# Where the weights of the eight experts stand, and how many slots the chosen blocks share

## The chip, the cores and the metric

The kernel runs on one core of a Trainium2 chip. The core has TensorE (PE) for matrix products, VectorE (DVE), ScalarE (ACT) and GpSimd (POOL) for the rest, and SyncE (SP), which here only issues transfers. The time is that of one execution on the device in microseconds, the median over runs. The profile is taken from one execution of its own.

## What is computed

Four transformer layers, each an attention over a context of 77 rows and a feed-forward part with routed experts, on an input of 2 x 512 rows of 128. The change lies in the feed-forward parts of layers 1, 2 and 3. Each of them has eight experts, of which every row uses two. Cut to what matters, from layer 3:

```python
logits = xf @ w_router
probs = jax.nn.softmax(logits, axis=-1)
topk_w, topk_idx = jax.lax.top_k(probs, TOP_K)
...
h = jnp.einsum('te,ieh->tih', xf, w1) + b1
h = jax.nn.gelu(h)
out = jnp.einsum('tih,ihe->tie', h, w2) + b2
out = jnp.sum(out * weights[..., None], axis=1)
```

## The kernel before

The kernel is written engine by engine, with semaphores between the engines; each engine runs its own list in order.

Rows are sorted by expert before the products. VectorE works out for each of a batch's 512 rows the two places it goes to (route_slots), GpSimd writes the rows there with indirect transfers into a buffer in device memory (dispatch), and SyncE reads them back as blocks of 128 rows (load_rows). A batch has 15 blocks (BLOCKS), a layer two batches, so 30 blocks (ALL). Block m of a batch belongs to expert m for m below 8 (E). The seven blocks from 8 to 14 (LATER) take what an expert has beyond 128 rows; their expert is known only at run time, and SyncE reads its number into a register (line 519) to address the weights.

For block n TensorE runs first(n) (line 1920, four products of 128 x 128 into the hidden layer) and second(n) (line 1929, four products back). In the trace each of these products is two rows, so that first or second is a group of eight. The order is first(0), first(1), second(0), first(2), second(1) and so on: first(n+1) stands ahead of second(n). Between them stand transposes of the block rows (rows_turn, line 1897, four blocks at a time) and products that prepare the next layer's attention: lines 1759 and 1764 (cross_scored), 1782 and 1788 (cross_vw). ScalarE applies the activation (line 988, or 985 in layer 2), VectorE copies the result out of PSUM (line 1530), and SyncE stores it to the row buffer (line 550). When a batch's blocks are stored, GpSimd gathers each row's two results (bring, line 689) and VectorE combines them. At four places of a stage VectorE does such a combine or a norm between two copies (the hooks of RETURN_AT).

The weights of one block are 128 x 1028 numbers, 514 KB. They go through a ring of six slots (RINGW, RING = 6). On SyncE's list the load of block n+6 (load_block, line 525) stands behind the store of block n, and waits until second(n) is done. So each of the 30 blocks has a load of its own, also when both batches use the same expert. The first six blocks of the next layer are loaded when the layer's last rows are gathered. load_rows for the second batch stands in the same list, at block 11 in layer 1 and at block 13 in layers 2 and 3 (ROWS_AT); a wait in it holds everything behind it. Layer 0 has sixteen experts and goes through the same ring, two experts to a step.

The small memsets pads(k) clear the tails of four score buffers for the attention of the next layer; they stand on GpSimd's list in the block stage of layer 1 and serve layers 2 and 3.

## Time and profile before

| | us |
|---|---|
| median of 3 runs | 797.68 (795.37 to 806.45) |
| the profiled execution | 798.55 |
| its span, from the first instruction to the last | 796.8 |
| block stage of layer 1 | 366 to 451 |
| block stage of layer 2 | 531 to 622 |
| block stage of layer 3 | 699 to 776 |

The limits of the three stages are read from the timeline of TensorE (first products of line 1920 to the last of line 1929). A row of a timeline has the start in us from the start of the span, the length, the engine, the line, the operation with what it writes and reads, the shapes and the number of instructions merged; in brackets stands how long the engine was idle before it, and what ended that. A q behind an engine's name means its sequencer, as for the issue of a transfer.

### The profile page before, as it was taken

How to read it: one execution, taken by the hardware profiler on the slowest of the kernel's cores; microseconds unless marked ns; L12 is line 12 of the kernel's file. 1: busy time of each engine (PE TensorE's matmuls, PEld its weight loads, DVE VectorE, ACT ScalarE, POOL GpSimd, SP SyncE). 2: the span in 40 equal slices, each digit the busy share in tenths (PEclk: the TensorE clock that was granted, in tenths of full speed). 3: DMA queues.
4: the chain of work that ended last, by engine and by line, in shares of the span. 5: the costliest groups of instructions: out<-in, count | busy, mean ns of one | idle time of the engine just before them, and what ended most of it. 6: DMA issues, size and time to landing. Idle time of an engine off the chain costs nothing.

```text
span 796.8 us, 12399 instructions
## 1 busy us (share of the span) xinstructions
PE 605.6 (76%) x4217; PEld 457.4 (57%) x4218; DVE 439.3 (55%) x1162; ACT 386.5 (49%) x1143; POOL 219.0 (27%) x277
## 2 busy tenths in 40 slices
PE   3061799576779999887979867799789669888790
PEld 2040389445542223226969746689779457788690
DVE  4968844577677777754403586754003478642131
ACT  4510065354403677675636647634224467465360
POOL 1013100122140000132363243463331324333213
PEclk9575699869895999999979989989889879899895
DMA  9200046000497000043877340017567140058671
GB/s 351 118 1 0 0 158 235 6 0 1 134 223 120 2 2 2 1 176 104 260 227 209 107 180 2 1 38 248 184 203 215 43 159 1 8 165 289 198 241 56
DMA packets 53732, 92.99 MB, mean 117 GB/s; under 512 B 5494, under 2 KB 37059, under 8 KB 53411
## 3 DMA queue, kind: packets, MB, share of 16 engines
q1 hardware_dynamic: 50598, 85.90, 33.9%
q0 software_dynamic: 3072, 6.30, 2.7%
q8 instruction: 34, 0.56, 0.3%
q14 instruction: 28, 0.23, 0.1%
HBM read 77.79 MB, written 16.78 MB: 119 GB/s over the span
## 4 chain that ended last, share of the span: by engine, by line
PE 49%; DVE 24%; POOL 7%; DMA 7%; issue 6%; ACT 6%; SPq 1%; POOLq 0%; DVEq 0%; ACTq 0%
PE PS L1920 7%; PE PS L1929 7%; PE PS L2202 4%; PE PS L1843 3%; PE PS L2164 3%; POOL rows L662 3%; PE PS L2192 3%; POOL BIG L689 3%; DVE MX L1603 2%; PE PS L1830 2%; DVE NTOP L1366 2%; DMA Y<-rows 2%; PE PS L2047 2%; PE PS L1726 2%; PE PS L1853 1%
## 5 line engine op out<-in xcount | busy, mean ns | idle before, releaser
L1530 DVE COPY YT<-PS 128x128 f32<-128x128 f32 x90 | 26.0, 292 | 164.8 <-PE PS L1929 154.3
L1920 PE MATMUL PS<-BIG,RINGW 128*128 128x128 f32 x720 | 100.6, 285 | 5.8 <-issue 4.7
L1929 PE MATMUL PS<-RINGW,BIG 128*128 128x128 f32 x720 | 99.0, 282 | 3.4 <-ACT BIG L988 2.5
L1920 PEld LDWEIGHTS PS<-BIG,RINGW 128*128 128x128 f32 x720 | 91.9, 200 | 10.1 <-issue 8.9
L1929 PEld LDWEIGHTS PS<-RINGW,BIG 128*128 128x128 f32 x720 | 91.0, 198 | 4.7 <-ACT BIG L988 3.4
L1603 DVE TENSOR_REDUCE MX<-PS 128x2 f32<-128x1024 f32 x64 | 78.5, 1226 | 24.5 <-PE PS L2164 22.4
L988 ACT ACTIVATE BIG<-PS,RINGW 128x128 f32<-128x128 f32 x240 | 68.4, 370 | 36.9 <-PE PS L1920 36.1
L689 POOL DMA_INDIRECT BIG<-rows,RG x48 | 47.3, 986 | 108.5 <-DMA rows<-YT 95.7
L662 POOL DMA_INDIRECT rows<-XH,RG x48 | 49.0, 1020 | 77.4 <-DVE RG L1483 64.8
L1843 PE MATMUL PS<-BIG 128*128 128x128 f32 x400 | 56.8, 294 | 7.5 <-DVE X L1684 3.5
L1843 PEld LDWEIGHTS PS<-BIG 128*128 128x128 f32 x400 | 52.7, 205 | 16.6 <-issue 15.0
L645 POOL TENSOR_TENSOR BIG<-BIG,REC 128x616 f32<-128x616 f32 x32 | 40.0, 1249 | 66.9 <-DVE REC L1376 66.9
L1830 PE MATMUL PS<-BIG,HTR 128*128 128x308 f32 x128 | 45.2, 484 | 6.3 <-ACT BIG L842 4.7
L1853 PE MATMUL PS<-Ct,BIG 128*128 128x128 f32 x200 | 33.5, 306 | 21.2 <-ACT BIG L851 21.1
L2192 PE MATMUL PS<-BIG 75*128 75x512 bf16 x128 | 44.4, 406 | 6.1 <-ACT YT L1044 1.7
L836 ACT ACTIVATE BIG<-BIG 128x308 f32<-128x308 f32 x40 | 18.4, 461 | 60.2 <-DVE BIG L1367 60.2
L2164 PE MATMUL PS<-BIG 72*128 72x512 bf16 x128 | 43.2, 429 | 5.7 <-DVE MX L1603 3.1
L1044 ACT ACTIVATE BIG<-PS 128x512 f32<-128x512 f32 x64 | 34.8, 595 | 15.0 <-PE PS L2192 14.3
L1853 PEld LDWEIGHTS PS<-Ct,BIG 128*128 128x128 f32 x200 | 26.7, 160 | 25.5 <-DVE BIG L1380 15.3
L851 ACT ACTIVATE BIG<-PS 128x384 f32<-128x384 f32 x80 | 30.8, 445 | 19.1 <-PE PS L1853 19.1
L842 ACT ACTIVATE BIG<-PS,NTOP 128x77 f32<-128x77 f32 x128 | 39.4, 323 | 0.0
L1366 DVE TENSOR_REDUCE NTOP<-PS 128x8 f32<-128x616 f32 x32 | 25.6, 798 | 21.9 <-PE PS L1830 21.5
(357 smaller groups left out, 1134.3 us busy)
## 6 DMA issues: line engine op xcount, KB each, us to landing
RINGW<-up SPq DMA_DIRECT2D x106, 514.0 KB, 4.7
rows<-YT SPq DMA_DIRECT2D x90, 64.0 KB
scratch<-RINGW SPq DMA_DIRECT2D x12, 384.0 KB, 4.6
Wt<-wpack SPq DMA_DIRECT2D x1, 2961.0 KB
BIG<-rows SPq DMA_DIRECT2D x6, 448.0 KB, 4.8
rows<-up SPq DMA_DIRECT2D x2, 1216.0 KB, 9.3
BIG<-scratch SPq DMA_DIRECT2D x2, 1024.0 KB
BIG<-scratch SPq DMA_DIRECT2D x2, 768.0 KB
```

What stands on the lines that cost most here:

```text
L662: nc.gpsimd.indirect_dma_start(rows[b], at, XH[:, HT * b + t, :], None).then_inc(sem(f"dispatched{b}"), 16)
L689: nc.gpsimd.indirect_dma_start(YG[k, b][:, t, i, :], None, rows[b], at).then_inc(sem(f"returned{b}"), 16)
L988: ins = nc.scalar.activation(HBLK[n % 2][:, ch, :], PS[:, 1 + n % 2, ch * P:(ch + 1) * P], func, bias=RINGW[:, ring_slot(base + n), 2 * F ...
L1366: st.do(v.tensor_reduce(ntop, raw, AX.X, ALU.max, negate=True))
L1603: v.tensor_reduce(MX[g % 2][:, 2 * (un % 2):2 * (un % 2) + 2, un // 2], PS[:, 2 * (i % 2):2 * (i % 2) + 2, :], AX.X, ALU.max, negate=True) ...
L1830: ins = mm(PS[:, 2 * (s % 2) + n, 0:4 * C], tile_of(HTR, b, j), keys, start=True, stop=True)
L1843: ins = mm(PS[:, 7, 0:D], x["pt"][u % 3][:, i * P:(i + 1) * P], x["vw"][:, t // HT, hh, i, :], start=(hh == 0 and i == 0), stop=(hh == per ...
L1853: ins = tp(PS[:, 4 + n, (i - 3 * n) * P:(i - 3 * n + 1) * P], x["sc"][u % 4][:, i * P:(i + 1) * P], ident)
L1920: ins = mm(PS[:, 1 + n % 2, ch * P:(ch + 1) * P], RINGW[:, ring_slot(base + n), ch * P:(ch + 1) * P], XT[g % 2][:, (i % 4) * P:(i % 4 + 1) ...
L1929: ins = mm(PS[:, 3 + n % 2, 0:D], HBLK[n % 2][:, ch, :], RINGW[:, ring_slot(base + n), F + ch * D:F + (ch + 1) * D], start=(ch == 0), stop ...
L2164: ins = mm(PS[:, 2 * (i % 2) + x, :], QS[0:72, h, q0:q0 + P], KS[0:72, h, cols(b)], start=True, stop=True)
L2192: mm(PS[:, 4 + idx % 2, :], KS[0:75, h, k0:k0 + P], QS[0:75, h, cols(b)], start=True, stop=True)\
```

## The change

RING becomes 7, and a block's weights are found by its place in the batch. Blocks 0 to 6 of both batches use the seven slots of RINGW, loaded once a layer; block 7 of both uses slot 0 of a new buffer, LATEW, loaded once a layer; blocks 8 to 14 share the other three slots of LATEW (CHOSEN = 3) and keep a load each, by register. LATEW lies over memory that the attentions use (values and scores), so the load of expert 7 waits for the attention's last product, pads(k) is done once a layer behind the last second(n), and one of the gathered-row buffers moves (YG_AT). The load of chosen block i+3 stands behind the store of block i; the load of expert 7 and the first three chosen loads stand around load_rows of the first batch.

```diff
@@ -27,7 +27,8 @@
 PAIRS = E0 // 2
 KEEP = 5
 EPS = 1e-5
-RING = 6
+RING = 7
+CHOSEN = 3
 UB = 5
 UW = UB * P
 UK = 8 * C
@@ -287,8 +288,33 @@
         XS1 = big_from(7000, P, BLOCKS * D).rearrange("p (n d) -> p n d", n=BLOCKS)
         XS2 = big_from(21504, P, LATER * D).rearrange("p (n d) -> p n d", n=LATER)
         PLACED = [ACC[:, 0:HT, :], ACC[:, HT:NT, :], Y[:, 0:HT, :], YT[:, N:2 * N].rearrange("p (e r) -> p e r", e=HT)]
-        YG_AT = {(1, 0): 9000, (1, 1): 10024, (2, 0): 19584, (2, 1): 8192, (3, 0): 3072, (3, 1): 4096}
+        YG_AT = {(1, 0): 9000, (1, 1): 10024, (2, 0): 0, (2, 1): 8192, (3, 0): 3072, (3, 1): 4096}
         YG = {kb: big_from(at, P, HT * 2 * D).rearrange("p (t i d) -> p t i d", t=HT, i=2) for kb, at in YG_AT.items()}
+
+        LATEW = big_from(17024, P, (1 + CHOSEN) * UPW).rearrange("p (n w) -> p n w", n=1 + CHOSEN)
+
+        def weights(n):
+
+            i, m = n % ALL, n % BLOCKS
+            if m < RING:
+                return RINGW[:, m, :]
+            return LATEW[:, 0 if m < E else 1 + chosen_of(i) % CHOSEN, :]
+
+        def chosen_of(i):
+
+            return LATER * (i // BLOCKS) + i % BLOCKS - E
+
+        def block_loaded(eng, n):
+
+            k, i, m = n // ALL + 1, n % ALL, n % BLOCKS
+            if m < RING:
+                eng.wait_ge(sem(f"expert_loaded{m}"), 16 * (len(range(m, E0, RING)) + k))
+            elif m < E:
+                eng.wait_ge(sem("late_loaded"), 16 * k)
+            else:
+                d = chosen_of(i)
+                each = len(range(d % CHOSEN, B * LATER, CHOSEN))
+                eng.wait_ge(sem(f"chosen_loaded{d % CHOSEN}"), 16 * ((k - 1) * each + d // CHOSEN + 1))
 
         def rows_in(k, lo, hi):
 
@@ -373,10 +399,6 @@
             before = BLOCKS * ((g - 1) // 4) + group_of(g - 1).start
             return max(before, first - 4) + (k == 1 and g == 4)
 
-        def ring_slot(n):
-
-            return (E0 + n) % RING
-
         def tiles(bank):
             return PS[:, bank, :].rearrange("p (t d) -> p t d", t=HT)
 
@@ -507,22 +531,19 @@
                         sp.wait_ge(sem(f"spilled1_{which}"), 16 * 3)
                         stack(1, which, every, "stacked_second")
 
-            def load_block(n):
-
-                k, b, i = n // ALL + 1, n % ALL // BLOCKS, n % BLOCKS
-                if i < E:
-                    src = up[E * (k - 1) + i]
-                else:
-                    if i == E:
-                        sp.wait_ge(sem("experts_known"), route(k, b) + 1)
-                    chosen = ROUTE[b].expert_int[0:1, i - E:i - E + 1]
-                    src = up[sp.value_load(chosen, min_val=0, max_val=E - 1) + E * (k - 1)]
-                if n >= RING:
-                    sp.wait_ge(sem("block_out"), n - RING + 1)
-                else:
-                    sp.wait_ge(sem("expert_used"), E0)
-                r = E0 + n
-                sp.dma_start(RINGW[:, r % RING, :], src).then_inc(sem(f"expert_loaded{r % RING}"), 16)
+            def load_expert(k, m):
+
+                to = sem(f"expert_loaded{m}") if m < RING else sem("late_loaded")
+                sp.dma_start(weights(ALL * (k - 1) + m), up[E * (k - 1) + m]).then_inc(to, 16)
+
+            def load_chosen(k, d):
+
+                b, m = d // LATER, d % LATER
+                if m == 0:
+                    sp.wait_ge(sem("experts_known"), route(k, b) + 1)
+                chosen = ROUTE[b].expert_int[0:1, m:m + 1]
+                src = up[sp.value_load(chosen, min_val=0, max_val=E - 1) + E * (k - 1)]
+                sp.dma_start(weights(ALL * (k - 1) + BLOCKS * b + E + m), src).then_inc(sem(f"chosen_loaded{d % CHOSEN}"), 16)
 
             def load_rows(k, b):
 
@@ -537,10 +558,18 @@
                     src = rows[b][lo * P:hi * P, :].rearrange("(n p) d -> p n d", p=P)
                     sp.dma_start(rows_in(k, lo, hi), src).then_inc(sem(f"rows_loaded{b}_{n}"), 16)
 
-            for n in range(RING):
-                load_block(n)
+            sp.wait_ge(sem("expert_used"), E0)
+            for m in range(RING):
+                load_expert(1, m)
             for k in (1, 2, 3):
+                if k == 1:
+                    sp.wait_ge(sem("pv_done"), 32)
+                else:
+                    sp.wait_ge(sem("x_pv_done"), UNITS0[k] + 2 * NT)
+                load_expert(k, RING)
                 load_rows(k, 0)
+                for d in range(CHOSEN):
+                    load_chosen(k, d)
                 for i in range(ALL):
                     n = ALL * (k - 1) + i
                     if i == ROWS_AT[k]:
@@ -548,12 +577,13 @@
                     sp.wait_ge(sem("block_copied"), n + 1)
                     b, m = i // BLOCKS, i % BLOCKS
                     sp.dma_start(rows[b][m * P:(m + 1) * P, :], YS[n % 4]).then_inc(sem(f"block_stored{n % 4}"), 16)
-                    if i + RING < ALL:
-                        load_block(n + RING)
+                    if m >= E and chosen_of(i) + CHOSEN < B * LATER:
+                        load_chosen(k, chosen_of(i) + CHOSEN)
                 if k < 3:
+                    sp.wait_ge(sem("block_out"), ALL * k)
                     sp.wait_ge(sem("returned1"), 16 * 2 * HT * k)
-                    for n in range(ALL * k, ALL * k + RING):
-                        load_block(n)
+                    for m in range(RING):
+                        load_expert(k + 1, m)
             for b in range(B):
                 sp.wait_ge(sem("x_final"), b + 1)
                 sp.dma_start(out[:, half(b), :], X[:, half(b), :]).then_inc(sem("stored"), 16)
@@ -633,6 +663,9 @@
                 x = CROSS[k]
                 if k == 1:
                     ln(1, True)
+                else:
+                    pool.wait_ge(sem("block_out"), ALL * (k - 1))
+                    pads(k)
                 for u in range(NT * heads // 8):
                     if k > 1 and u == 0:
                         stored(k - 1, 1)
@@ -730,7 +763,6 @@
             cross_clear(2)
             dispatch_second(1)
             cross_setup(2, 16, 1)
-            pads(2)
             stored(1, 0)
             bring(1, 0)
             for n in range(2):
@@ -986,7 +1018,7 @@
                     else:
                         for ch in range(FC):
                             ins = nc.scalar.activation(HBLK[n % 2][:, ch, :], PS[:, 1 + n % 2, ch * P:(ch + 1) * P], func,
-                                                       bias=RINGW[:, ring_slot(base + n), 2 * F + ch:2 * F + ch + 1])
+                                                       bias=weights(base + n)[:, 2 * F + ch:2 * F + ch + 1])
                     ins.then_inc(sem("block_gelu"), 1)
                     for g in range(1, 8):
                         if n - 1 == turn_at(k, g):
@@ -1806,7 +1838,7 @@
                     query(0)
                     pe.wait_ge(sem("x_q_ready"), 1)
                 pe.wait_ge(sem("x_vw_ready"), VW0[k] + B * per)
-                pe.wait_ge(sem("pads_ready"), min(k, 2))
+                pe.wait_ge(sem("pads_ready"), k)
                 for s in range(units + 5):
                     if s < units:
                         t, hh = s // per, s % per
@@ -1909,7 +1941,7 @@
                 def first(n):
                     b, i = n // BLOCKS, n % BLOCKS
                     g = 4 * b + i // 4
-                    expert_ready(pe, E0 + base + n)
+                    block_loaded(pe, base + n)
                     if k > 1 and n < 2:
                         pe.wait_ge(sem("half_ready"), k - 1)
                     else:
@@ -1917,7 +1949,7 @@
                     if base + n >= 2:
                         pe.wait_ge(sem("block_gelu"), base + n - 1)
                     for ch in range(FC):
-                        ins = mm(PS[:, 1 + n % 2, ch * P:(ch + 1) * P], RINGW[:, ring_slot(base + n), ch * P:(ch + 1) * P],
+                        ins = mm(PS[:, 1 + n % 2, ch * P:(ch + 1) * P], weights(base + n)[:, ch * P:(ch + 1) * P],
                                  XT[g % 2][:, (i % 4) * P:(i % 4 + 1) * P], start=True, stop=True)
                     ins.then_inc(sem("block_hidden"), 1)
 
@@ -1927,7 +1959,7 @@
                         pe.wait_ge(sem("block_copied"), base + n - 1)
                     for ch in range(FC):
                         ins = mm(PS[:, 3 + n % 2, 0:D], HBLK[n % 2][:, ch, :],
-                                 RINGW[:, ring_slot(base + n), F + ch * D:F + (ch + 1) * D], start=(ch == 0), stop=(ch == FC - 1))
+                                 weights(base + n)[:, F + ch * D:F + (ch + 1) * D], start=(ch == 0), stop=(ch == FC - 1))
                     ins.then_inc(sem("block_out"), 1)
 
                 if k == 1:
```

The diff also puts five semaphores of layer 0 into one (l0_products); it changes neither an instruction nor an order there. TensorE, ScalarE and VectorE have the same instructions in the same order as before, with other waits and addresses. GpSimd has the four memsets of pads at another place and once more. SyncE's list changes.

SyncE at the start of the block stage of layer 2, before. The rows are the transfers of load_rows, the store of block 0, the load of block 6 by its number, then store, load, store, and the first register load, block 8's (TENSOR_LOAD and ISA read the register):

```order
L538 DMA Y<-rows 128x4x128 [waits dispatched0]
L538 DMA BIG<-rows 128x7x128
L550 DMA rows<-YT 128x128 [waits block_copied]
L525 DMA RINGW<-up 128x1028 [waits block_out]
L550 DMA rows<-YT 128x128 [waits block_copied]
L525 DMA RINGW<-up 128x1028 [waits block_out]
L550 DMA rows<-YT 128x128 [waits block_copied]
L519 TENSOR_LOAD RG [waits experts_known]
L519 ISA x2
L525 ISA [waits block_out]
L525 DMA RINGW<-up 128x1028
```

Before, every store is followed by one load, six blocks ahead.

The same place now: the load of expert 7, load_rows, and the first of three register loads (blocks 8, 9 and 10) that stand one behind the other:

```order
L537 DMA BIG<-up 128x1028 [waits x_pv_done]
L559 DMA Y<-rows 128x4x128 [waits dispatched0]
L559 DMA BIG<-rows 128x7x128
L545 TENSOR_LOAD RG [waits experts_known]
L545 ISA x2
L546 ISA
L546 DMA BIG<-up 128x1028
```

And what follows those three loads there: the stores of blocks 0 to 8 without a load between them, and behind the store of block 8 the load of block 11:

```order
L579 DMA rows<-YT 128x128 [waits block_copied] x9
L545 TENSOR_LOAD RG
L545 ISA x2
L546 ISA
L546 DMA BIG<-up 128x1028
```

So the first three register loads have moved ahead of the first store, and the later ones stand three blocks ahead of their use.

SyncE in layer 1 around load_rows of the second batch, before, from the load of block 16, which stands behind the store of block 10, to that of block 17:

```order
L525 DMA RINGW<-up 128x1028 [waits block_out]
L538 DMA BIG<-rows 128x4x128 [waits rows_turned,scores,dispatched1]
L538 DMA BIG<-rows 128x4x128
L538 DMA BIG<-rows 128x7x128
L550 DMA rows<-YT 128x128 [waits block_copied]
L525 DMA RINGW<-up 128x1028 [waits block_out]
```

The same place now, from the load of block 13, behind the store of block 10, to that of block 14:

```order
L546 DMA BIG<-up 128x1028
L559 DMA BIG<-rows 128x4x128 [waits rows_turned,scores,dispatched1]
L559 DMA BIG<-rows 128x4x128
L559 DMA BIG<-rows 128x7x128
L579 DMA rows<-YT 128x128 [waits block_copied]
L545 TENSOR_LOAD RG
L545 ISA x2
L546 ISA
L546 DMA BIG<-up 128x1028
```

The load behind the waiting load_rows was that of block 17, of the second batch; now it is that of block 14, of the first.

## Rows read from the trace of the kernel before

**Rows 1.** The page: part 4, the chain by line, and part 6, loads of weights.

```profile
PE PS L1920 7%; PE PS L1929 7%; PE PS L2202 4%; PE PS L1843 3%; PE PS L2164 3%; POOL rows L662 3%; PE PS L2192 3%; POOL BIG L689 3%; DVE MX L1603 2%; PE PS L1830 2%; DVE NTOP L1366 2%; DMA Y<-rows 2%; PE PS L2047 2%; PE PS L1726 2%; PE PS L1853 1%
...
RINGW<-up SPq DMA_DIRECT2D x106, 514.0 KB, 4.7
```

**Rows 2.** Timeline of layer 2's second batch: second(21), copies 21 and 23, first(26), first(29).

```profile
604.90 1.06 PE L1929 MATMUL PS<-RINGW,BIG 128*128 128x128 f32 x8
...
606.00 0.29 DVE L1530 COPY YT<-PS 128x128 f32<-128x128 f32 x1 [3.28 <-PE PS L1929]
...
607.40 0.35 SPq L525 DMA_DIRECT2D RINGW<-up  x1
...
611.36 0.29 DVE L1530 COPY YT<-PS 128x128 f32<-128x128 f32 x1 [0.68 <-PE PS L1929]
...
613.27 1.06 PE L1920 MATMUL PS<-BIG,RINGW 128*128 128x128 f32 x8
...
619.07 1.06 PE L1920 MATMUL PS<-BIG,RINGW 128*128 128x128 f32 x8
```

**Rows 3.** Transfers issued from 607 to 608 us: KB each, us to landing.

```profile
RINGW<-up SPq DMA_DIRECT2D x1, 514.0 KB, 3.6
```

**Rows 4.** Timeline of layer 1: copies 7 and 8, first(11), load_rows, transposes, copy 23, first(26), first(29).

```profile
390.34 0.49 DVE L1530 COPY YT<-PS 128x128 f32<-128x128 f32 x2
...
392.43 1.05 PE L1920 MATMUL PS<-BIG,RINGW 128*128 128x128 f32 x8
...
402.51 1.48 SPq L538 DMA_DIRECT2D BIG<-rows  x3
...
405.12 0.66 PE L1897 MATMUL PS<-Ct,BIG 128*128 128x128 f32 x4 [3.67 <-DMA BIG<-rows]
...
440.19 0.29 DVE L1530 COPY YT<-PS 128x128 f32<-128x128 f32 x1
...
440.70 1.06 PE L1920 MATMUL PS<-BIG,RINGW 128*128 128x128 f32 x8
...
447.61 1.06 PE L1920 MATMUL PS<-BIG,RINGW 128*128 128x128 f32 x8
```

**Rows 5.** Timeline of layer 3: copy 8, first(11), copy 23, first(26), first(29).

```profile
723.60 0.29 DVE L1530 COPY YT<-PS 128x128 f32<-128x128 f32 x1 [1.49 <-PE PS L1929]
...
726.51 1.16 PE L1920 MATMUL PS<-BIG,RINGW 128*128 128x128 f32 x8 [0.40 <-DMA RINGW<-up]
...
765.55 0.29 DVE L1530 COPY YT<-PS 128x128 f32<-128x128 f32 x1 [1.50 <-PE PS L1929]
...
767.46 1.06 PE L1920 MATMUL PS<-BIG,RINGW 128*128 128x128 f32 x8
...
772.82 1.06 PE L1920 MATMUL PS<-BIG,RINGW 128*128 128x128 f32 x8
```

**Rows 6.** Chain of waits in layer 3 (start, us, what): transfers from issue to landing.

```profile
721.60 4.86 DMA RINGW<-up
...
734.72 7.00 DMA Y<-rows
```

**Rows 7.** Windows in layer 1: length, TensorE busy, granted clock, DMA share and GB/s.

```profile
406.00:410.00 4.00, 3.49 (x16) 0.50 1.03 286
...
414.00:418.00 4.00, 4.00 (x24) 0.75 0.25 90
```

**Rows 8.** Timeline, single waits: layer 0, layer 1's start and memsets, attention 2, layer 2.

```profile
119.62 2.25 PE L2068 MATMUL PS<-YT,RINGW 128*128 128x64 f32 x16 [0.32 <-DMA RINGW<-up]
...
365.41 0.66 PE L1897 MATMUL PS<-Ct,BIG 128*128 128x128 f32 x4 [0.44 <-DMA BIG<-rows]
...
408.18 0.27 POOL L654 MEMSET BIG<- 128x24 f32 x4
...
466.64 2.32 DVE L1509 SCALAR_TENSOR_TENSOR ACC<-BIG,RG,ACC 128x128 f32<-128x128 f32 x8 [1.13 <-DMA BIG<-rows,RG]
...
565.98 2.45 PE L1764 MATMUL PS<-BIG,Wt 64*128 64x154 f32 x12 [4.24 <-POOL BIG L627]
```

29 lines of the change are left out of this document (15 added, 14 removed).

## The prediction

> **What bounds the kernel now.** I read the page first, then the chain of waits in the three block stages (366 to 451, 531 to 622 and 699 to 776 us), then the timelines of TensorE, VectorE and SyncE there. No engine is busy all the way; in the block stages the chain runs mostly through lines 1920 and 1929, first(n) and second(n), one after the other on TensorE; over the whole span they are its two largest entries, 7% each [rows 1]. The program issues 106 loads of 514 KB, with a median of 4.7 us from issue to landing [rows 1]. That is long beside a block: a half (first or second) takes 0.895 us, since the rows of first(26) and first(29) of layer 3, six halves apart, stand 5.36 us apart [rows 5]. What the reader should see is that the loads are nevertheless hidden: the ring of six issues the load of block n+6 once block n is copied, so eight halves, 7.2 us, lie between second(n) and first(n+6). Once, for the load issued at 721.60, that was too little, by 0.40 us at 726.51 [rows 5, 6].
>
> **The new lead.** The change removes 24 of 90 loads of layers 1 to 3 (30 to 22 a layer), but the 42 that read an expert from a register stay, and share three slots instead of six. The load of block i+3 is issued after block i is copied. Blocks 8 to 10 of a batch are loaded early; blocks 11 to 14 (26 to 29 in the second batch) are not. TensorE's order is second(i), first(i+2), second(i+1), first(i+3): two halves, 1.8 us, are all that covers the load.
>
> What it needs can be read off one block. In layer 2 second(21) starts at 604.90, its copy at 606.00, and the register load of SyncE leaves at 607.40: 1.10 and 1.40 us, the store and the register reads of line 519 included [rows 2]. A load with no other in flight lands in 3.6 us [rows 3]; with others in flight it took 4.86, and TensorE went on 0.05 us later [rows 5, 6]. So from the copy it is 1.40 + 3.6 + 0.05 = 5.05 us, and from the start of second(i) 6.15 us, where the order of the program gives three halves, 2.7 us. I take 3.6, because fewer loads are in flight; 4.86 is the other end. The Trainium skill, in DMA: Bandwidth & Descriptors, section Anatomy of one DMA, fits a transfer as about 2.0 us plus its bytes over 436 GB/s, an estimate of 3.2 us for 514 KB. The trace says 3.6; by the page each late load would cost 0.4 us less, and with nine of them in the sum the whole would be near 836.
>
> **Second batches.** first(26) waits for the copy of block 23 plus 5.05.
> - Layer 1: 440.19 + 5.05 = 445.2 against 440.70, late by 4.5 [rows 4].
> - Layer 2: 611.36 + 5.05 = 616.4 against 613.27, late by 3.1 [rows 2].
> - Layer 3: 765.55 + 5.05 = 770.6 against 767.46, late by 3.1 [rows 5].
>
> Together 10.7. Then the ring turns once more: first(29) cannot start before second(26) + 6.15, and second(26) stands three halves behind first(26), so 2.7 + 6.15 = 8.8 us between the two, plus what else stands there (1.1 of line 1782 in layer 1, 0.4 of a transpose in layer 2). Before it was 6.9, 5.8 and 5.4 [rows 2, 4, 5]. Added: 3.0, 3.5 and 3.5, together 10.0. Nothing behind it absorbs this: block 29's copy, store and gather end the layer.
>
> **The granted clock.** After the wait of 3.67 us at 405.12 the granted clock was 0.50, the level of 1.2 GHz, from 406 to 410, and still 0.75 in the mean from 414 to 418 [rows 4, 7]. The new waits of 3.1 to 4.5 us are close to it. If the three halves behind each run at that level, they and the pieces between take twice as long: 2.7 + 1.1, 2.7 + 0.4 and 2.7, together 9.6. I count it; without it the second batches cost 20.7, with it 30.3.
>
> **First batches.**
> - Layer 1. Blocks 7 and 8 are copied as a pair at 390.34; from the second, at about 390.6, first(11) is at 395.6 instead of 392.43. Block 14's load stands behind block 11's store, and that behind load_rows(1,1), whose wait ends at 402.51 and whose three issues take 1.48 [rows 4]. So it leaves at about 405.1 and lands behind the rows, in 4.86 to 7.0 us (a load, and a transfer that stood behind loads, [rows 6]), at 410.0 to 412.1. With first(14) and second(13) the transposes of 405.12 move to 411.8 or 413.9: +6.7 to +8.8. Before, TensorE ran at 1.2 GHz behind them for 8 us or more [rows 7]; if it doesn't after, the half of that, 4.4 at most, comes back, so +2.3 is the low end. I take 6.7.
> - Layer 2. TensorE waits 4.24 us for GpSimd's masks until 565.98 [rows 8], and first(11) is late ahead of that: hidden. What stays is the register read (1.40 less the 0.7 of store and plain load) ahead of the rows' load: +0.7.
> - Layer 3. first(11) goes to 723.60 + 5.05 = 728.65 against 726.51; first(13) to second(10) + 6.15 = 735.7; so the rows of the second batch, issued at 734.72 before, leave at 739.5. They took 7.0 behind loads [rows 6] and 2.6 in layer 1 (402.51 to 405.12, [rows 4]), giving +4.8 or +0.4; with halves at 1.2 GHz +8.0 or +3.6. I take 4.
>
> **The rest.** Expert 7's load now stands ahead of the rows of layer 1, and TensorE already waits 0.44 there [rows 8]: +0.5, between 0 and 1.3 (4.86 less 3.6). The memsets of pads(2), 0.27 us [rows 8], move to the start of the cross stage, and layer 3 gets its own. TensorE waits for them at its first unit, but VectorE waits 1.13 us there for the gathered rows anyway [rows 8]: nothing, or 0.5 if that cover goes. The seventh slot also serves layer 0, where one matmul group waited 0.32 on the ring [rows 8]: −0.4, between −1 and 0. In layers 2 and 3 the three register loads now precede the first store, so VectorE's fifth copy, which waits for that store, could be late: 0 to 1.5 each; I take 0. The renamed semaphores of layer 0 add no instruction.
>
> **Sum.** 30.3 + 6.7 + 0.7 + 4 + 0.5 − 0.4 = 41.8 us on the profiled execution's 798.55 gives 840.4. That execution was 0.9 above the median of the runs, so I say **839 us**.
>
> **Rivals.**
> - *The waits come, but TensorE stays at 2.4 GHz.* Then 20.7 + 2.3 + 0.7 + 0.4 + 0 − 0.4 = 23.7: 822. For it: the first wait is split by other pieces in places, and shorter than 3.67 in two layers. Against it: 0.50 after 3.67 us [rows 4, 7].
> - *The loads are hidden, and the change pays.* It needs a landing soon after the issue: 6.15 must fall to 2.7, so 514 KB in about 0.2 us, or TensorE held up elsewhere by 3.5 us at each place. Then the relief counts: rows in layer 3 at 2.6 instead of 7.0 and the 0.40 at 726.51, giving 798.6 − 4.8 = 794, not slower. The waits of TensorE in the first batches (4.24 and 3.67) speak for it there; in the second batches no such wait stands. The Trainium skill's Trainium Kernel Development and Optimization, section Best Practices, advises double buffering to overlap DMA with compute; by that three slots would do and the time would be that of this rival. The rows of one block bear it out only in layer 2's first batch.
> - *The queue clogs.* Landings of 4.86 (9 late loads, 1.26 each, +11), or the fifth copy late by 3: 851 to 855.
>
> **How the numbers follow.** Chances: the forecast 0.55 (830 to 848), clock kept 0.25 (822), hidden 0.08 (794), clogged 0.12 (851 and up). The range leaves out the hidden case and most of the clogged one: 818 to 852. A difference of 2%, 16 us, is about what a measurement of this kernel can tell from none. All cases but the hidden one lie above 814: slower 0.92, same 0.06, faster 0.02.
>
> **What would show it.** In the trace after: waits of first(n)'s matmuls, line 1952, on transfers from up, of 3 to 5 us, at blocks 11 and 26, and again at 14 or 28 and 29; 24 loads fewer; the granted clock at 0.50 behind these waits; register loads leaving 1.4 us after the copy. I am wrong if first(26) follows second(24) without a wait, if loads land in under 2 us, or if the clock stays at 1.00 behind the waits.

## The result and the profile after

| | median us | range, runs | ratio to the kernel before |
|---|---|---|---|
| before | 800.39 | 794.54 to 806.45, 10 | |
| after | 841.28 | 835.88 to 851.76, 10 | 1.0514, 95% interval 1.0463 to 1.0565 |

The change makes the kernel about 41 us slower, 5.1%. The profiled execution that came with these runs (854.21 us) was a disturbed one, longer already in layer 0, so the rows of after are read from a second profile of the same kernel, of 844.30 us with a span of 842.2 (run after_again below). The page of after:

```profile
span 842.2 us, 12379 instructions
...
L1952 PE MATMUL PS<-BIG 128*128 128x128 f32 x384 | 59.3, 303 | 33.7 <-DMA BIG<-up 33.7
...
BIG<-up SPq DMA_DIRECT2D x45, 514.0 KB, 3.7
RINGW<-up SPq DMA_DIRECT2D x37, 514.0 KB, 5.9
```

Line 1952 is first(n) with weights from LATEW. Ahead of its products TensorE stood idle for 33.7 us, all of it on loads from up. 82 loads are left of the 106 of [rows 1], and those into LATEW land in 3.7 us in the median: about as fast as the single load of [rows 3], 3.6. The 5.9 of RINGW comes from loads issued seven in a row ahead of a layer, on which no first(n) waits. The late loads became fewer and not slower; they became late.

The timeline of TensorE in after shows where. Line 1929 is rows_turn, line 1952 first(n); a group of 8 is one block, the groups of 16 are first(0) and first(1).

```profile
370.95 1.11 PE L1929 MATMUL PS<-Ct,BIG 128*128 128x128 f32 x4 [2.29 <-DMA BIG<-rows]
...
401.68 2.07 PE L1952 MATMUL PS<-BIG 128*128 128x128 f32 x8 [3.34 <-DMA BIG<-up]
...
416.92 1.16 PE L1952 MATMUL PS<-BIG 128*128 128x128 f32 x8 [3.48 <-DMA BIG<-up]
...
421.36 2.05 PE L1952 MATMUL PS<-BIG,RINGW 128*128 128x128 f32 x8 [0.73 <-issue]
...
457.31 2.07 PE L1952 MATMUL PS<-BIG 128*128 128x128 f32 x8 [4.44 <-DMA BIG<-up]
...
469.72 1.16 PE L1952 MATMUL PS<-BIG 128*128 128x128 f32 x8 [1.26 <-DMA BIG<-up]
...
552.06 1.95 PE L1952 MATMUL PS<-BIG,RINGW 128*128 128x128 f32 x16
...
638.56 1.16 PE L1952 MATMUL PS<-BIG 128*128 128x128 f32 x8 [3.02 <-DMA BIG<-up]
...
646.32 1.77 PE L1952 MATMUL PS<-BIG 128*128 128x128 f32 x8 [1.84 <-DMA BIG<-up]
...
649.59 1.30 PE L1952 MATMUL PS<-BIG 128*128 128x128 f32 x8
...
730.33 1.95 PE L1952 MATMUL PS<-BIG,RINGW 128*128 128x128 f32 x16
...
806.97 1.98 PE L1952 MATMUL PS<-BIG 128*128 128x128 f32 x8 [2.96 <-DMA BIG<-up]
...
815.80 1.16 PE L1952 MATMUL PS<-BIG 128*128 128x128 f32 x8 [3.22 <-DMA BIG<-up]
...
818.14 1.16 PE L1952 MATMUL PS<-BIG 128*128 128x128 f32 x8 [0.29 <-DMA BIG<-up]
```

The rows at 401.68 and 416.92 are first(11) and first(14) of layer 1, that at 421.36 first(15); 457.31, 638.56 and 806.97 are first(26) of the three layers, 646.32 and 815.80 first(28) of layers 2 and 3, and 469.72, 649.59 and 818.14 first(29). The waits stand at blocks that the prediction named. To set the stages beside those before, three more rows of the timeline before are needed, first(0) and first(1) of layers 1 to 3:

```profile
366.85 2.02 PE L1920 MATMUL PS<-BIG,RINGW 128*128 128x128 f32 x16 [0.78 <-ACT BIG L973]
...
531.65 1.95 PE L1920 MATMUL PS<-BIG,RINGW 128*128 128x128 f32 x16
...
699.59 1.95 PE L1920 MATMUL PS<-BIG,RINGW 128*128 128x128 f32 x16
```

Counted from first(0), first(26) of layer 1 came at 73.85 before (440.70 − 366.85, [rows 4]) and at 84.47 after: 10.6 later, of which the last 4.44 are the wait in its own row, so 6.2 come from the first batch. From first(26) to first(29) it took 6.91 before and 12.41 after: 5.5 more. The same for the other layers:

| us longer than before | layer 1 | layer 2 | layer 3 | sum |
|---|---|---|---|---|
| first batch (first(26) late, less its wait) | 6.2 | 1.9 | 5.8 | 13.9 |
| wait of first(26) | 4.4 | 3.0 | 3.0 | 10.4 |
| first(26) to first(29) | 5.5 | 5.2 | 5.8 | 16.5 |

Together 40.8 of the 45.4 us between the two spans. Layer 1's first(0) is 6.0 later, and the rest, −1.4, lies in the attentions between the stages. So the time went where the blocks are, and most of it to the second batches.

The clock is in the windows of after (length, busy time of PE, PEld, DVE, ACT, POOL, the granted clock, DMA share, GB/s), during and behind the wait of first(26) in layer 1:

```profile
453.00:457.20 4.20, 0.00 (x0) 0.00 (x0) 1.31 (x5) 0.15 (x1) 0.58 (x1) 0.80 0.69 176
457.30:462.00 4.70, 4.70 (x22) 4.70 (x23) 0.82 (x2) 1.14 (x4) 0.00 (x0) 0.50 0.23 91
```

TensorE does nothing for the length of the wait, and runs the 4.7 us behind it at 0.50, the level of 1.2 GHz. A first(n) takes 2.07 us there instead of the 1.06 of [rows 2].

### The profile page after: what moved, and what is told of

The parts are those of the page before. It is cut to its first block, busy times and chain, and to the rows that moved or that the text cites. A ratio compares the mean times of both kernels' runs of the same rounds, so it can differ in the third digit from the quotient of the medians.

```text
span 852.1 us, 12379 instructions
## 1 busy us (share of the span) xinstructions
PE 629.6 (74%) x4217; PEld 477.2 (56%) x4218; DVE 438.9 (52%) x1162; ACT 386.3 (45%) x1143; POOL 218.6 (26%) x281
## 3 DMA queue, kind: packets, MB, share of 16 engines
q1 hardware_dynamic: 47142, 73.27, 27.5%
## 4 chain that ended last, share of the span: by engine, by line
PE 42%; DVE 22%; DMA 11%; POOL 8%; issue 7%; ACT 6%; SPq 2%; POOLq 0%; DVEq 0%; ACTq 0%
PE PS L1952 6%; PE PS L1961 6%; POOL rows L695 4%; DMA BIG<-up 4%; PE PS L2234 3%; PE PS L1875 3%; DVE MX L1635 3%; PE PS L2196 3%; POOL BIG L722 2%; PE PS L2224 2%; PE PS L2100 2%; DMA rows<-YT 2%; PE PS L1862 1%; PE PS L2079 1%; PE PS L1885 1%
## 5 line engine op out<-in xcount | busy, mean ns | idle before, releaser
L1952 PE MATMUL PS<-BIG 128*128 128x128 f32 x384 | 59.2, 303 | 40.4 <-DMA BIG<-up 40.4
L1952 PEld LDWEIGHTS PS<-BIG 128*128 128x128 f32 x384 | 52.2, 211 | 44.7 <-DMA BIG<-up 44.1
L1020 ACT ACTIVATE BIG<-PS,BIG 128x128 f32<-128x128 f32 x128 | 36.5, 368 | 63.0 <-PE PS L1952 62.6
L1875 PE MATMUL PS<-BIG 128*128 128x128 f32 x400 | 57.0, 294 | 7.4 <-DVE X L1716 3.6
L1875 PEld LDWEIGHTS PS<-BIG 128*128 128x128 f32 x400 | 53.0, 206 | 16.7 <-issue 15.3
L1961 PE MATMUL PS<-BIG 128*128 128x128 f32 x384 | 60.7, 311 | 1.5 <-DVE YT L1562 1.1
L1961 PEld LDWEIGHTS PS<-BIG 128*128 128x128 f32 x384 | 56.7, 227 | 1.8 <-issue 1.3
L1952 PE MATMUL PS<-BIG,RINGW 128*128 128x128 f32 x336 | 48.2, 291 | 5.0 <-issue 4.2
L1952 PEld LDWEIGHTS PS<-BIG,RINGW 128*128 128x128 f32 x336 | 44.1, 205 | 7.9 <-issue 7.7
L2196 PE MATMUL PS<-BIG 72*128 72x512 bf16 x128 | 41.3, 412 | 8.2 <-DVE MX L1635 5.8
L1961 PE MATMUL PS<-RINGW,BIG 128*128 128x128 f32 x336 | 44.7, 276 | 2.1 <-ACT BIG L1020 1.5
L1961 PEld LDWEIGHTS PS<-RINGW,BIG 128*128 128x128 f32 x336 | 40.9, 192 | 2.6 <-ACT BIG L1020 1.8
```

The costliest lines, as they stand in the source:

```text
L1020: ins = nc.scalar.activation(HBLK[n % 2][:, ch, :], PS[:, 1 + n % 2, ch * P:(ch + 1) * P], func, bias=weights(base + n)[:, 2 * F + ch:2 * ...
L1875: ins = mm(PS[:, 7, 0:D], x["pt"][u % 3][:, i * P:(i + 1) * P], x["vw"][:, t // HT, hh, i, :], start=(hh == 0 and i == 0), stop=(hh == per ...
L1952: ins = mm(PS[:, 1 + n % 2, ch * P:(ch + 1) * P], weights(base + n)[:, ch * P:(ch + 1) * P], XT[g % 2][:, (i % 4) * P:(i % 4 + 1) * P], st ...
L1961: ins = mm(PS[:, 3 + n % 2, 0:D], HBLK[n % 2][:, ch, :], weights(base + n)[:, F + ch * D:F + (ch + 1) * D], start=(ch == 0), stop=(ch == F ...
L2196: ins = mm(PS[:, 2 * (i % 2) + x, :], QS[0:72, h, q0:q0 + P], KS[0:72, h, cols(b)], start=True, stop=True)
```

## The experiments

The theory is that a load issued behind block i for block i+3 has too little lead, and that the waits it leaves bring the low clock with them. The main rival is that other parts of the change cost the time: the seventh slot, expert 7's load ahead of the rows, moved buffers, more loads ahead of the first stores. All ratios are to the kernel before, timed on the same chip.

**short: the short lead alone, in the kernel before.**

```diff
-                    if i + RING < ALL:
+                    if i + RING < ALL and (i + RING) % BLOCKS < 11:
                         load_block(n + RING)
+                    if i + 3 < ALL and (i + 3) % BLOCKS >= 11:
+                        load_block(n + 3)
```

> The kernel before, with its ring of six and its 106 loads, and one edit: the loads of blocks 11 to 14 of each batch stand behind the store of block n-3 instead of n-6. No weight stays on chip. Theory (the lead alone makes the loss, and what stays on chip neither gives nor costs much): as the changed kernel, 836 to 848. Rival (the loss comes from the other edits): 797 to 806, as before. If the lead costs 41 and the 24 loads fewer were worth something, it ends above the changed kernel by that.

Measured: 845.95 us, ratio 1.0634 (1.0550 to 1.0719). Its timeline has first(26) of layer 1 with the wait that after has:

```profile
452.34 2.08 PE L1922 MATMUL PS<-BIG,RINGW 128*128 128x128 f32 x8 [4.38 <-DMA RINGW<-up]
```

Nothing stays on chip here, all 106 loads are made, no buffer moves, and the loss is all there. It is 1.2 points above the ratio of after, with intervals that touch (1.0565 and 1.0550): what stays on chip, the 24 loads fewer among it, may be worth something like that or nothing (the second measurement of after, 1.0571, is only 0.6 points below short), and nothing near what the lead costs.

**freed: the lead given back in the second batches of the change.** Blocks 26 to 29 (FREED is 10, the number of the first of them among the chosen) take resident slots that are free by then.

```diff
+            if m >= E and chosen_of(i) >= FREED:
+                return RINGW[:, chosen_of(i) - FREED, :]
...
-                    if m >= E and chosen_of(i) + CHOSEN < B * LATER:
+                    if m >= E and chosen_of(i) + CHOSEN < FREED:
                         load_chosen(k, chosen_of(i) + CHOSEN)
+                    if 17 <= i < 17 + B * LATER - FREED:
+                        load_chosen(k, FREED + i - 17)
```

> The last four chosen blocks of the second batch (26 to 29) no longer share the three slots: their experts are loaded into the resident slots of experts 0 to 3, which no block uses any more once blocks 15 to 18 are done, and the loads stand behind the stores of blocks 17 to 20, nine halves and more ahead. The number of loads and all else stays as in the changed kernel. Theory (the short lead of three slots costs the time): the waits of first(26), first(28) and first(29) on transfers go in all three layers, and with them the second halves of the sum, about 30 us: 841 falls to about 811 (808 to 816). Rival (the other edits cost it: seventh slot, expert 7 ahead of the rows, moved buffers): no change, 838 to 844. Rival (another wait stands right behind): the transfers' waits go but less than half of the 30 us returns, 826 or more.

Measured: 820.34 us, ratio 1.0223 (1.0099 to 1.0348), so about 23 us of the 30 (by the two intervals, 9 to 37). On the 800.39 of the result the ratio makes 818, a little above the 808 to 816 that I expected. The timeline of layer 1, first(25) and first(26):

```profile
458.50 1.06 PE L1962 MATMUL PS<-BIG 128*128 128x128 f32 x8
...
460.29 1.06 PE L1962 MATMUL PS<-BIG,RINGW 128*128 128x128 f32 x8
```

They stand 1.79 us apart, with no wait, and from first(26) to first(29) it takes 6.91, 5.79 and 5.36 us in the three layers: to 0.01 us what it took before (6.91, 5.80, 5.36). The second batches' loss is gone to the last piece. The 7 us between 23 and 30 lie inside these intervals, so nothing has to explain them. What is left of the loss lies in the first batches, which wait as in after and vary: up to first(25) they are 16.1 us longer than before in this kernel's profiled execution, the longest of its four runs, and 13.4 in that of after.

**early: the same slots, loads issued sooner.** The second piece stands in load_chosen, between the register read and the load.

```diff
+                    if m >= E and chosen_of(i) + CHOSEN < B * LATER:
+                        load_chosen(k, chosen_of(i) + CHOSEN, n)
                     sp.wait_ge(sem("block_copied"), n + 1)
...
+                if behind is not None:
+                    sp.wait_ge(sem("block_out"), behind + 1)
```

> The late loads of the changed kernel are issued sooner: SyncE reads the register ahead, waits for second(i) alone instead of for the copy, and issues the load before block i's store. From the start of second(i) to the restart of TensorE the prediction counts 1.10 + 1.40 + 3.6 + 0.05 = 6.15 us; with the issue right behind the end of second(i), about 1.0, it is 1.0 + 3.6 + 0.05 = 4.65: 1.5 less for each turn of the ring. Theory (the whole way from the block to the landing is the price): two turns in each second batch, three in the first batch of layer 1, one or two in that of layer 3, 10 to 11 turns of 1.5, so 12 to 17 us: 841 falls to 824 to 829. Rival (a transfer's landing is set by the queue and not by its issue): loads leave 1.5 us sooner and land when they landed before, 838 to 844.

Measured: 820.09 us, ratio 1.0331 (1.0234 to 1.0428), 15 us less than after. The place to look at is block 23 of layer 1: second(23), the load for block 26, the copy of block 23, first(26). In after the copy and the load read so (timelines of VectorE and SyncE):

```profile
452.18 0.29 DVE L1562 COPY YT<-PS 128x128 f32<-128x128 f32 x1
...
453.56 0.34 SPq L546 DMA_DIRECT2D BIG<-up  x1
```

and with the early issue:

```profile
442.26 1.06 PE L1963 MATMUL PS<-BIG 128*128 128x128 f32 x8
...
443.49 0.34 SPq L548 DMA_DIRECT2D BIG<-up  x1
...
445.87 0.29 DVE L1564 COPY YT<-PS 128x128 f32<-128x128 f32 x1
...
447.88 1.16 PE L1954 MATMUL PS<-BIG 128*128 128x128 f32 x8 [1.33 <-DMA BIG<-up]
```

In after second(23) started at 448.58; the copy came 3.6 us behind it, since VectorE was in a combine, and the load 1.38 behind the copy. Here the load leaves 1.23 after the start of second(23), 2.4 ahead of the copy, and the wait falls from 4.44 to 1.33. So what the change pays for is the whole way from the product to the landing: VectorE's list, the store, the register read and the transfer.

**dummy and fill_all: the loads and waits stay, TensorE doesn't idle.** Ahead of a late first(n) it repeats that block's products with other weights, into the bank that first(n) then overwrites; dummy in the second batches and at one block of layer 1, fill_all at nearly every late block.

```diff
+                    for ch in range(FC * fill):
+                        mm(PS[:, 1 + n % 2, ch % FC * P:(ch % FC + 1) * P], weights(base)[:, ch % FC * P:(ch % FC + 1) * P],
+                           XT[g % 2][:, (i % 4) * P:(i % 4 + 1) * P], start=True, stop=True)
+                    if fill:
+                        block_loaded(pe, base + n)
```

> In place of idling, TensorE repeats products whose results are overwritten, ahead of its wait for the late load: 3 groups of four before first(14) of layer 1, in the second batches 4, 3 and 2 groups before first(26) of layers 1, 2 and 3, and 1 or 2 before first(27), first(28) and first(29). The loads and their waits stay. In the changed kernel's trace 9 halves behind these waits run at the level of 1.2 GHz, 0.97 us longer each, 12 pieces with the attention products between them. Theory (the waits make the clock fall and the low clock is a price of its own): 5 to 11 us return, 841 falls to 830 to 836. Rival (the clock falls for another reason, or what it costs is hidden in the next wait): 840 to 845, the fillers that overrun a landing costing up to 0.9 each.

Measured: 836.82 us, ratio 1.0541 (1.0442 to 1.0639). No gain that the time shows: the ratio is that of the rival. In its trace the second batches are shorter, from first(25) to first(29) 24.1 us over before instead of the 27.5 of after, but in the first batch of layer 3, where it has no fillers, the clock fell behind a wait and stayed low over the batch's end:

```profile
763.16 1.16 PE L1960 MATMUL PS<-BIG 128*128 128x128 f32 x8 [3.12 <-DMA BIG<-up]
...
768.98 2.05 PE L1960 MATMUL PS<-BIG,RINGW 128*128 128x128 f32 x8 [0.73 <-issue]
```

It left the question open, and fill_all asked it again with fillers in both batches:

> The changed kernel, with TensorE repeating products whose results are overwritten ahead of nearly every wait for a late load in both batches (two to four groups of four, 0.9 us each, at the first of a batch and one to three at the others). Loads stay. Theory (the waits make the clock fall, and this is a price of its own): after has 22 halves at 1.2 GHz in the three block stages where before has 10, some 9 us more; 5 to 9 of them return, ratio 1.040 to 1.045 instead of 1.051. Rival (what the clock gives back is lost in the next wait, since the landing sets the time): ratio 1.050 or more.

Measured: 825.99 us, ratio 1.0305 (1.0219 to 1.0391). 17 us less than after, about twice what I expected. The timeline of layer 1, the fillers (line 1956) ahead of first(26) and what follows, and the window behind the wait:

```profile
445.33 3.74 PE L1956 MATMUL PS<-BIG,RINGW 128*128 128x128 f32 x32
...
449.81 1.16 PE L1961 MATMUL PS<-BIG 128*128 128x128 f32 x8 [0.74 <-DMA BIG<-up]
```

```profile
449.80:454.50 4.70, 4.69 (x42) 4.69 (x43) 0.89 (x2) 2.50 (x9) 0.00 (x0) 1.00 0.38 123
```

The load still ends the wait, but TensorE goes on at 1.00: 42 pieces in 4.7 us, where after had 22. Counted from first(0) to first(29), the stages are 7.3, 6.3 and 5.0 us shorter than in after. Of these 18.7 us, 16.1 lie ahead of first(25) and 2.7 between first(26) and first(29). In the second batches little returns, as the rival had it: the landing sets the time there, and first(29) starts 0.9, 0.4 and 0.5 us behind the landing of its load, so the fillers ahead of it overran. In the first batches more returns than I counted, since the products between the halves and the halves that the kernel before also runs at 1.2 GHz come back as well (9 halves there take over 1.4 us, in fill_all 5). The 16.1 is not the clock's alone: up to first(25) the first batches of after are 13.4 us longer than before in one execution and 9.3 in the other.

**short4: one block more of lead, in the kernel before.**

```diff
-                    if i + 3 < ALL and (i + 3) % BLOCKS >= 11:
-                        load_block(n + 3)
+                    if i + 4 < ALL and (i + 4) % BLOCKS >= 11:
+                        load_block(n + 4)
```

> The kernel before, with the loads of blocks 11 to 14 of each batch behind the store of block n-4: one block more of lead than where it cost 45 us or so. From the start of second(i) to first(i+4) the order has five halves, 4.5 us, and other products in places, against the 6.15 that a register load needs. Theory (only what the lead lacks is paid, once a batch): first(26) late by 0.3, 0 and 1.4 in layers 1 to 3, first(11) of layer 1 late by 2.9 but followed by a wait for rows that takes it up, the rest hidden: 0 to 5 us on the time before, ratio 1.000 to 1.006. Rival (a load behind a block's store costs whatever the lead, by its register read and the queue): half or more of the 45, ratio 1.03 or more.

Measured: 810.56 us, ratio 1.0129 (1.0065 to 1.0193). Most of the 50 us that short lost is back with one block, so it is the lead and not the register read; but 10 us stay where I expected 5 at most. Layer 3, first(26) to first(29), the loads for blocks 26, 28 and 29, and VectorE between the copies of blocks 23 and 24:

```profile
774.60 0.35 SPq L525 DMA_DIRECT2D RINGW<-up  x1
...
775.20 2.31 DVE L1511 SCALAR_TENSOR_TENSOR ACC<-BIG,RG,ACC 128x128 f32<-128x128 f32 x8
...
778.23 1.16 PE L1922 MATMUL PS<-BIG,RINGW 128*128 128x128 f32 x8 [1.16 <-DMA RINGW<-up]
...
778.33 0.29 DVE L1532 COPY YT<-PS 128x128 f32<-128x128 f32 x1
...
780.07 0.36 SPq L525 DMA_DIRECT2D RINGW<-up  x1
...
780.51 1.16 PE L1922 MATMUL PS<-BIG,RINGW 128*128 128x128 f32 x8 [0.23 <-DMA RINGW<-up]
...
781.73 0.35 SPq L525 DMA_DIRECT2D RINGW<-up  x1
...
784.12 1.16 PE L1922 MATMUL PS<-BIG,RINGW 128*128 128x128 f32 x8 [1.55 <-DMA RINGW<-up]
...
786.82 1.16 PE L1922 MATMUL PS<-BIG,RINGW 128*128 128x128 f32 x8 [0.65 <-DMA RINGW<-up]
```

The first wait is 1.16 for an expected 1.4. I had said that it is paid once; it is paid four times, with two reasons to be seen in these rows. Block 24's copy comes at 778.33, behind VectorE's combine (layer 3 has one such place, layers 1 and 2 have four and three), so the load for block 28 leaves at 780.07 and first(28) waits. And loads that overlap take longer: the first took 3.6 us to TensorE's restart (774.60 to 778.23), the last, with the one of 780.07 still under way, 5.1 (781.73 to 786.82).

**spread and best: the change with no short lead.** Blocks 11 to 14 go into the slots of experts 3 to 6, which are read again for the second batch; 26 loads a layer.

```diff
+SLOT = {3: 3, 4: 4, 5: 5, 6: 6, 10: 0, 11: 1, 12: 2, 13: 3}
...
+                    if 3 <= i < 7:
+                        load_chosen(k, i)
+                    if 11 <= i < 15:
+                        load_expert(k, i - E)
+                    if 15 <= i < 22:
+                        load_chosen(k, LATER + i - BLOCKS)
```

> The changed kernel with no load at a short lead. Chosen blocks 11 to 14 of the first batch go into the slots of experts 3 to 6, behind the stores of blocks 3 to 6, eight blocks ahead; experts 3 to 6 are read again behind the stores of blocks 11 to 14, seven blocks ahead of their use; the second batch's chosen blocks go into the three slots behind the stores of blocks 15 to 17 and into the slots of experts 0 to 3 behind those of blocks 18 to 21. 26 loads a layer instead of 30 before and 22 after. Theory (the short lead is the whole loss): both batches' waits on transfers from up go, 41 us return, and the ratio to the kernel before is 0.99 to 1.005. Rival (expert 7 ahead of the rows, the seventh slot, three register loads ahead of the first stores, moved buffers cost something of their own): these stay, and the ratio is 1.01 or more; the traces so far have 1.7 us for the first of these and 0.7 each in layers 2 and 3 for the third.

Measured: 796.57 us, ratio 0.9940 (0.9903 to 0.9977). On its page first(n), line 1962, has no wait for a load left:

```profile
L1962 PE MATMUL PS<-BIG,RINGW 128*128 128x128 f32 x528 | 77.0, 294 | 5.2 <-issue 4.4
```

The row of the groups from LATEW has none either. All that the change lost returns, and perhaps a little more (the interval lies under 1, the difference is under 1%). The seventh slot, the load of expert 7 ahead of the rows, the moved buffers and the three early register loads are all still in this kernel, so the main rival is answered: together they cost nothing that the time shows. best adds two moves in SyncE's list:

```diff
-                load_expert(k, RING)
+                if k > 1:
+                    load_expert(k, RING)
                 load_rows(k, 0)
-                for d in range(CHOSEN):
-                    load_chosen(k, d)
+                if k == 1:
+                    load_expert(k, RING)
...
-                    if 3 <= i < 7:
+                    if i < 7:
```

> As spread, and two more edits: in layer 1 the load of expert 7 stands behind the rows of the first batch instead of ahead of them, and the first three register loads of a layer stand behind the stores of blocks 0 to 2 instead of ahead of them. Theory: TensorE's wait for the first rows in layer 1 falls back from 2.0 to 2.4 us to 0.4 to 0.7, and VectorE's wait on a store at its sixth copy goes: 2 to 3 us less than spread. Rival (these waits are hidden or return elsewhere): as spread within 1 us.

Measured: 792.90 us, ratio 0.9929 (0.9889 to 0.9969). Against spread that is 0.1 points, which these intervals can't tell from nothing, as the rival had it; the 2 to 3 us are not shown by the time. In the trace the wait for layer 1's first rows is 0.91 us, between the 2.29 of after and the 0.44 of [rows 8].

**best_fill: the clock in what both kernels share.** Fillers ahead of the waits for GpSimd's masks and for the second batch's rows in layers 2 and 3, which stand in the kernel before as well. At both places another wait moves ahead of the fillers.

```diff
+            def filler(bank, groups):
+                for ch in range(FC * groups):
+                    mm(PS[:, bank, ch % FC * P:(ch % FC + 1) * P], ident,
+                       ident, start=True, stop=True)
...
+                    if k == 3:
+                        filler(6, 4)
                     pe.wait_ge(sem("x_kv_masked"), (k - 1) + 1)
...
+                    if g == 4 and k > 1:
+                        filler(0, {2: 3, 3: 4}[k])
                     if at.start in (0, 4, 8):
```

> As best, with filler products whose results are overwritten ahead of three waits that this kernel shares with the kernel before: four groups of four products (3.6 us at 2.4 GHz) ahead of the wait for GpSimd's masks in layer 2 (4.20 us), three ahead of the second batch's rows in layer 2 (2.47 us), four ahead of those in layer 3 (3.92 us). Nothing else moves. In the trace of best 9 halves behind these waits are long (1.48 to 2.07 us instead of 1.06), 7.7 us in sum, and the products of lines 1807 and 2008 between them with them. Theory (a wait of some us makes the clock fall, whoever is waited for): 6 to 9 us less than best, ratio 0.982 to 0.986. Rival (what comes back is lost to the next wait on rows or masks, or the fillers overrun): 0.990 to 0.996.

Measured: 788.80 us, ratio 0.9830 (0.9781 to 0.9879), the fastest of all. In best, the row of first(12) in layer 2, which stands behind the masks' wait, and the window there:

```profile
569.14 2.07 PE L1963 MATMUL PS<-BIG,RINGW 128*128 128x128 f32 x8
```

```profile
566.00:571.00 5.00, 4.32 (x20) 4.01 (x21) 0.00 (x0) 1.01 (x2) 0.62 (x2) 0.58 0.00 0
```

and in best_fill, the fillers (line 1793), the products of the masks' wait and first(12), again with the window:

```profile
562.90 3.74 PE L1793 MATMUL PS<-Ct 128*128 128x128 f32 x32
567.26 1.42 PE L1815 MATMUL PS<-BIG,Wt 64*128 64x154 f32 x12 [0.62 <-POOL BIG L668]
568.61 1.16 PE L1973 MATMUL PS<-BIG,RINGW 128*128 128x128 f32 x8
```

```profile
565.00:570.00 5.00, 4.38 (x39) 4.02 (x38) 0.00 (x0) 1.20 (x3) 2.20 (x6) 1.00 0.00 0
```

GpSimd ends the wait in both (4.20 us in best); the granted clock is 0.58 in the mean of the one window and 1.00 in the other.

**after_again: the change once more.**

> The changed kernel once more, for a profile beside the experiments of the same session. Its profiled execution reached layer 1's first block 14.1 us later than the kernel before, though nothing of the change but the seventh slot in layer 0 and expert 7's load (1.6 us) stands ahead of it. Theory (the other 12 us are that execution's own, not the change's): first(0) of layer 1 at 368 to 374, as in the traces of the experiments that share this part (371.15 and 371.32), and the block stages longer than before by 40 us together. Rival (the change costs time in layer 0 or the first attention): first(0) at 378 or later again.

Measured: 846.41 us, ratio 1.0571 (1.0497 to 1.0645). first(0) of layer 1 is at 372.84, so most of the delay ahead of the first block was that one execution's own. 6.0 us to the 366.85 before remain. 1.85 of them are the wait for rows (2.29 less 0.44). The other 4 lie in layer 0 and the first attention, and I did not settle them: short4, which has none of the change, reached first(0) at 372.61, so executions differ by as much. In the nine traces with the change it stands at 371.1 to 381.0, in the three without at 366.9, 367.4 and 372.6, so a cost of some us there is not excluded.

## Why the prediction was right, and where its steps were off

839 us were predicted, 841.28 measured, for the reason given: late loads, above all in the second batches. The nearness of the two numbers is in part luck, since terms that were too large and too small cancel.

- *The way of a load (5.05 us behind the copy, 6.15 behind the start of second(i)).* Right. The waits of first(26) were to be 4.5, 3.1 and 3.1; they are 4.44, 3.02 and 2.96. The register load of after leaves 1.38 after the copy (452.18 to 453.56) for 1.40, and TensorE restarts 3.75 us later (457.31) for 3.65. On the second turn first(29) starts 6.12, 6.17 and 6.62 us behind second(26) (463.60, 643.42 and 811.52) for 6.15. By the fit of the Trainium skill (DMA: Bandwidth & Descriptors, section Anatomy of one DMA) 514 KB are estimated at 3.2 us. The Trainium skill gives that fit for transfers issued by GpSimd, which the prediction left out. The loads here are issued by SyncE, and their median into LATEW is 3.7.
- *Second turn of the ring and low clock, first(26) to first(29).* Predicted 6.8, 6.6 and 6.2, measured 5.5, 5.2 and 5.8. The mis-sized term is the clock: I let all three halves and the pieces between run at 1.2 GHz. From first(26) to second(26) it takes 6.3, 4.9 and 4.6 us, against 3.8, 3.1 and 2.7 in my count at 2.4 GHz: 6.1 for the clock instead of 9.6. In layer 1 the pieces run at 1.2 GHz up to 462.0, in layer 2 first(26) still takes 1.16 and only later halves are longer (first(28) 1.77). The sum went by first(29) alone; in layers 2 and 3 the longer wait of the second turn is that of first(28) (1.84 and 3.22).
- *The clock as a whole.* The rival "TensorE stays at 2.4 GHz" was put at 822, 17 us under the forecast. fill_all is nearest to that rival: 1.0305 times 800.39 is 825. But the totals agree by luck. The rival takes 9.6 off the second batches and 8.0 off the first (6.7 to 2.3 in layer 1, 4 to 0.4 in layer 3); fill_all got back 2.7 from first(26) to first(29), some 4.5 without what its fillers overran, and 16.1 ahead of first(25), part of which the kernel before pays too.
- *First batches.* Layer 1: 6.7 predicted, 6.2 measured, but by another wait than I named. I had the load of block 14 held by load_rows until 405.1. In after load_rows (line 559) finds its waits over and leaves right behind the load of block 13; the load of block 14 waits for block 11's copy, which is late since the groups behind first(11)'s wait ran at 1.2 GHz. SyncE and VectorE in layer 1 of after, load_rows, the copy and the load:

```profile
407.33 1.48 SPq L559 DMA_DIRECT2D BIG<-rows  x3
...
411.21 0.29 DVE L1562 COPY YT<-PS 128x128 f32<-128x128 f32 x1 [5.42 <-PE PS L1961]
...
412.60 0.35 SPq L546 DMA_DIRECT2D BIG<-up  x1
```

  So that number was luck. Layer 2: 0.7 against 1.9. Layer 3: 4 against 5.8; the rows left 6.2 later than before, for 4.8, and landed in 4.2, between the 2.6 and the 7.0 that I weighed, and first(16) ran at 1.2 GHz (2.08), which in before only first(15) does. These are the terms that vary most between executions (in layer 3, at first(17), 5.7 us later than before in after and 9.4 in dummy, which up to there has the same products).
- *Expert 7 ahead of the rows.* 0.5 predicted, at most 1.3; measured 1.85, outside the bounds. I had it slow the rows' read. It holds up what that read waits for. GpSimd's last scatter and SyncE's issues in layer 1, before and after:

```profile
360.62 0.96 POOL L662 DMA_INDIRECT rows<-XH,RG  x1 [0.30 <-issue]
```

```profile
364.10 0.33 SPq L537 DMA_DIRECT2D BIG<-up  x1
368.01 1.48 SPq L559 DMA_DIRECT2D BIG<-rows  x3
...
364.28 0.95 POOL L695 DMA_INDIRECT rows<-XH,RG  x1 [0.30 <-issue]
```

  Before, the rows' read left at 362.86, 1.28 after the last scatter's issue ended (361.58). After, the 514 KB of expert 7 leave beside the last scatters, and it is 2.78 (365.23 to 368.01). In best, with that load behind the rows, it is 1.37 again. In all seven traces with the load ahead it is 2.70 to 2.93, in the five others 1.28 to 1.38. A bound from the landing of the transfer itself was the wrong bound; the wait ahead of its issue had to be costed too.
- *VectorE's copy behind the stores.* I took 0 of 0 to 1.5. In layer 3 of after VectorE idled 3.08 us ahead of its fifth copy, at 747.37, until a store was done; second(4) had ended at 745.69, so about 1.6 of that is the store's, a little over my bound, and first(9) came 1.0 late; in best, with the three loads behind those stores, first(9) was where it was before. So 1.0 there.
- *Pads, layer 0.* TensorE waits 0.48 for line 687 at each of the two later attentions, inside my 0 to 0.5; the attentions between the stages are not longer in sum. The 0.4 from the seventh slot can't be seen among the 4 us by which executions differ there.
- *The rivals.* The loads were not hidden: first(26) waits in all three layers. The Trainium skill advises double-buffering to overlap DMA with compute (Trainium Kernel Development and Optimization, section Best Practices). Here the number of buffers did not settle it, the lead did: loads three blocks ahead cost 50 us in short, four 10, six next to nothing before. The queue did not clog: loads into LATEW land in 3.7 us in the median.

## What to carry to other kernels

A ring's slots are worth what they give in lead: count the halves between the release of a slot and its next use, and set against them the whole way of a load, from the releasing product through the copying engine's list, the store, the address read and the landing. A change that saves transfers may take that lead away from those that remain; here 24 loads fewer were worth little, and the 24 chosen loads left with three halves of lead where they need seven cost about 41 us, clock and all. With loads placed seven or eight blocks ahead, in slots that were free by then, the kernel was 0.7% faster than before (0.3 to 1.1); which part of it gains that is not shown. Price a wait of TensorE with what follows it, and look in the trace for slow groups behind the waits that are already there.

## What the hardware showed that I had not expected

- How much the low clock costs: with every load still issued late, fillers alone took the ratio from 1.0514 to 1.0305, and from 0.9929 to 0.9830 where the waits are for masks and rows. Where a wait is left behind the fillers (0.74 us at first(26)) they cost nothing; ahead of first(29) they overran the landing by 0.4 to 0.9.
- The clock does not fall behind every wait alike. In after, first(n) takes 2.07 us behind a wait of 3.34 (401.68) and 1.16 behind one of 3.48 (416.92), where the low clock comes with the block behind (421.36, 2.05).
- A load of 514 KB beside GpSimd's scatters made the wait for these 1.5 us longer (2.78 against 1.28).
